# Layer 3 of a four-layer network on eight cores: order of the projection products, and who adds the experts' output

### Which function is being tuned?

```python
xn = _layernorm(x)
x = x + _L3_attn_ref(xn, ...) + _L3_ffn_ref(xn, ...)

def _mamba(x, W_in, W_conv, b_conv, W_x, W_dt, b_dt, A_log, Dp, W_out):   # once forward, once on the flipped sequence
    xp, z = jnp.split(x @ W_in.T, 2, axis=-1)                             # inner width 256 = 2 halves of 128
    xc = silu(conv(xp) + b_conv)                                          # 4 taps
    dt, Bm, Cm = jnp.split(xc @ W_x.T, [8, 8 + 16], axis=-1)
    dt = jax.nn.softplus(dt @ W_dt.T + b_dt)
    A = -jnp.exp(A_log)
    # scan over time: h = h * exp(dt A) + (dt xc) B ;  y = sum over 16 states of h C
    y = (y + xc * Dp) * silu(z)
    return y @ W_out.T
# _L3_attn_ref(x): return x + 0.5 * (y_fwd + y_bwd), where both branches read a layernorm of x

# _L3_ffn_ref: experts, each token goes to the one with the largest logit
for e in range(8):
    mask = (top1 == e)
    h = gelu(flat_x * mask @ W1[e] + b1[e])
    out = out + (h @ W2[e] + b2[e]) * mask
```

### What does the change do?

- The backward direction's `z` products come directly behind the four groups of `xp` products, before the masks, and its SiLU goes ahead of the forward one; the masks' four banks are now 2 to 5 instead of 2, 3, 6 and 7, so the masks wait until all `xp` are copied out.
- The backward `x` product moves ahead of the forward `dt` product. The fill ahead of the forward `x` has 2 products instead of 3 and waits for the backward `z`.
- TensorE adds the experts' output to bank 0, as a product with a doubled identity (made by ScalarE in the second half of the masks); GpSimd's addition into `x` is gone.
- TensorE gets 4 fills between the last-but-one and the last product of the sum over states, and 3 fills before the last two output products.

```diff
--- before.py
+++ after.py
@@ -2091,8 +2091,8 @@
 
         pe.wait_ge(self.in_out, CI * (i + 1))
         if i == 0:
-            pe.wait_ge(self.in_out, 2 * CI)
-            fill(self.k, pe, self.banks[5], 3)
+            pe.wait_ge(self.z_out, CI)
+            fill(self.k, pe, self.banks[7], 2)
         pe.wait_ge(self.xc_out, CI * (i + 1))
         if i == 0:
             pe.wait_ge(self.wx_out, 2 * len(self.DIRS))
@@ -2108,9 +2108,8 @@
     def tensor_dt(self, pe, i):
 
         pe.wait_ge(self.xdt_out, i + 1)
-        pe.wait_ge(self.in_out, 2 * CI)
         if i:
-            pe.wait_ge(self.z_out, CI)
+            pe.wait_ge(self.z_out, 2 * CI)
         for c in range(CI):
             pe.matmul(self.dt_bank(i, c), self.k.w(f"{self.DIRS[i]}dt")[0:DT_RANK, c * P:(c + 1) * P], self.xdt[i][:, :],
                       start=True, stop=True).then_inc(self.dt_in, 1)
@@ -2123,16 +2122,15 @@
         pe.wait_ge(norm.ready, norm.parts)
         self.tensor_in(pe, 0, 0)
         self.tensor_in(pe, 1, 0)
-        mix.tensor_masks(pe, 0)
-        mix.tensor_masks(pe, 1)
+        self.tensor_in(pe, 1, 1)
+        mix.tensor_masks(pe, 0, self.in_out)
+        mix.tensor_masks(pe, 1, self.in_out)
         self.tensor_x(pe, 0)
         pe.wait_ge(mix.mask_out, EXPERTS)
         self.tensor_in(pe, 0, 1)
+        self.tensor_x(pe, 1)
         self.tensor_dt(pe, 0)
-        self.tensor_in(pe, 1, 1)
-        self.tensor_x(pe, 1)
         self.tensor_dt(pe, 1)
-        pe.wait_ge(self.z_out, 2 * CI)
         fill(self.k, pe, self.banks[6], 5)
         pe.wait_ge(self.soft_out, 2 * CI)
         pe.wait_ge(self.rows_out, 2)
@@ -2167,10 +2165,14 @@
                 if j < self.NU - 1:
                     pe.wait_ge(self.hc1_out, j + 1)
                 else:
+                    mix.tensor_add(pe, banks[0])
+                    pe.wait_ge(self.dbu_out, self.NU)
+                    fill(k, pe, banks[1], 4)
                     pe.wait_ge(self.hc_last, 1)
                 pe.matmul(y, w("ident"), self.hc[:, j % self.HCS, 1, :], start=False,
                           stop=(n == N_STATE - 1)).then_inc(self.ysum, 1)
             yield
+        fill(k, pe, banks[1], 3)
         for c in range(CI):
             pe.wait_ge(self.gated, 2 + c)
             ins = self.tensor_out(pe, 1, c)
@@ -2192,7 +2194,7 @@
     def scalar_z(self, act, i):
 
         for c in range(CI):
-            act.wait_ge(self.in_z, CI * i + c + 1)
+            act.wait_ge(self.in_z, CI * (1 - i) + c + 1)
             act.activation(self.z[i][:, c, :], self.bank(i, CI + c), ACT.Silu).then_inc(self.z_out, 1)
 
     def scalar_xdt(self, act, i):
@@ -2208,13 +2210,13 @@
             for c in range(CI):
                 act.wait_ge(self.in_in, CI * i + c + 1)
                 act.activation(self.xp[i][:, c, self.PAD:self.PAD + T], self.bank(i, c), ACT.Copy).then_inc(self.in_out, 1)
+        self.scalar_z(act, 1)
         mix.scalar_masks(act, 0)
         self.scalar_x(act, 0)
         mix.scalar_masks(act, 1)
         self.scalar_xdt(act, 0)
+        self.scalar_x(act, 1)
         self.scalar_z(act, 0)
-        self.scalar_x(act, 1)
-        self.scalar_z(act, 1)
         self.scalar_xdt(act, 1)
         for i, d in enumerate(self.DIRS):
             for c in range(CI):
@@ -2335,7 +2337,7 @@
         self.gate(dve, 1, 0)
         self.gate(dve, 1, 1)
         dve.wait_ge(self.o_in, 1)
-        dve.wait_ge(mix.added, 2)
+        dve.wait_ge(mix.added, 1)
         done(dve.scalar_tensor_tensor(k.x[:, :], banks[0], 0.5, k.x[:, :], ALU.mult, ALU.add))
 
     def gpsimd_weights(self, pool):
@@ -2376,7 +2378,7 @@
             ys = self.ys[i][:, 0, :]
             pool.tensor_tensor(ys, ys, self.hc[:, h, 0, :], ALU.add).then_inc(self.sum_out, 1)
             if u == N_STATE - 1:
-                pool.wait_ge(self.z_out, CI)
+                pool.wait_ge(self.z_out, 2 * CI)
                 pool.wait_ge(self.sum_out, N_STATE)
                 pool.tensor_tensor(ys, ys, self.z[0][:, 0, :], ALU.mult).then_inc(self.gated_f, 1)
             yield
@@ -2403,6 +2405,7 @@
         self.cw_t = s.sb("chosen_t", [E, T], BF16)
         self.hid = s.sb("hid", [P, self.PAIR, NF, T])
         self.sel, self.mask = buffers[0], s.sb("mask", [P, E, T], mybir.dt.uint8)
+        self.twice, self.twice_out = s.sb("twice", [P, P]), s.sem("top_twice_out")
         self.cw_f, self.b2_t = s.sb("chosen_f", [E, T]), s.sb("b2_t", [E, P])
         self.lg_ps = y_bank[:, 0:NT * E].rearrange("p (t e) -> p t e", t=NT)
         self.loads = [s.sem(f"expert_load{i}") for i in range(self.SLOTS)]
@@ -2434,10 +2437,11 @@
             ins = pe.matmul(self.lg_ps[:, t, :], k.xn[:, t * P:(t + 1) * P], w("gate"), start=True, stop=True)
         ins.then_inc(self.lg_in, 1)
 
-    def tensor_masks(self, pe, half):
+    def tensor_masks(self, pe, half, in_out):
 
         if half == 0:
             pe.wait_ge(self.cw_out, 1)
+            pe.wait_ge(in_out, 2 * CI)
             for t in range(NT):
                 ins = pe.transpose(self.mask_ps[3][0:EXPERTS, t * P:(t + 1) * P], self.cw[:, t, :], self.k.w("ident"))
             ins.then_inc(self.turned, 1)
@@ -2489,6 +2493,12 @@
         if half:
             ins.then_inc(self.y_in, 1)
 
+    def tensor_add(self, pe, bank):
+
+        pe.wait_ge(self.y_out, EXPERTS)
+        pe.wait_ge(self.twice_out, 1)
+        pe.matmul(bank, self.twice[:, :], self.sel, start=False, stop=False)
+
     def tensor_bias(self, pe, bank):
 
         pe.matmul(bank, self.b2_t[:, :], self.cw_f[:, :], start=True, stop=False)
@@ -2501,6 +2511,8 @@
             act.activation(self.cw_f[:, :], self.mask_ps[3][0:EXPERTS, :], ACT.Copy).then_inc(self.cw_t_out, 1)
             act.wait_ge(self.turned, 2)
             act.activation(self.b2_t[:, :], self.mask_ps[2][0:EXPERTS, 0:P], ACT.Copy, scale=2.0).then_inc(self.cw_t_out, 1)
+        else:
+            act.activation(self.twice[:, :], self.k.w("ident"), ACT.Copy, scale=2.0).then_inc(self.twice_out, 1)
         for e in range(4 * half, 4 * half + 4):
             act.wait_ge(self.mask_in, e + 1)
             act.activation(self.mask[:, e, :], self.mask_ps[e % 4], ACT.Copy).then_inc(self.mask_out, 1)
@@ -2552,11 +2564,6 @@
 
         x = self.k.x[:, :]
         pool.tensor_tensor(x, x, self.k.xn[:, :], ALU.add).then_inc(self.added, 1)
-        for _ in range(self.outputs(EXPERTS - 1)):
-            yield
-        pool.wait_ge(self.y_out, EXPERTS)
-        pool.wait_ge(self.added, 1)
-        pool.tensor_tensor(x, x, self.sel, ALU.add).then_inc(self.added, 1)
         yield
 
 
@@ -2568,7 +2575,7 @@
         banks = [psum[:, i, :] for i in range(8)]
         buffers = (s.sb("norm_cen", [P, T])[:, :], s.sb("norm_sq", [P, T])[:, :])
         norm = Norm(k, s, "main", k.x[:, :], k.xn[:, :], banks[0], buffers=buffers, bank2=banks[1], spare=banks[4])
-        ssm, mix = StateSpace(k, s, banks, psum[:, 2:4, :], buffers), Top1Mixture(k, s, banks[4:6], banks[6], banks[2:4] + banks[6:8], buffers)
+        ssm, mix = StateSpace(k, s, banks, psum[:, 2:4, :], buffers), Top1Mixture(k, s, banks[4:6], banks[6], banks[2:6], buffers)
         with nc.Block() as block:
             @block.sync
             def _(sp):
```

### What did one profiled run look like?

How to read it: one execution, slowest core, us unless ns; L and a number is a source line. 1 busy time by engine, 2 the same in 40 slices (tenths; PEclk the granted TensorE clock), 3 DMA queues, 4 the chain that set the end, 5 groups by cost and what they waited for, 6 DMA issues and landing times. The chain is left out here.

```text
span 665.9 us, 7071 instructions; the slowest of 8 cores (659.3 to 665.9 us)
## 1 busy us (share of the span) xinstructions
PE 575.0 (86%) x1887; PEld 260.8 (39%) x1887; DVE 487.8 (73%) x980; ACT 340.3 (51%) x715; POOL 275.9 (41%) x268
## 2 busy tenths in 40 slices
PE   5878788898987988779999998998989889797985
PEld 2444343333543443344444544334552234232431
DVE  3798887657868788456778562695737799999994
ACT  0446688574567797323241212645615878646510
POOL 0472235333973454200000000331121499999994
PEclk9897697868986799897999999999997789989987
DMA  8950002221122124150131100000040246444330
GB/s 236 359 189 0 1 0 49 47 49 40 38 58 49 32 41 81 32 176 1 48 94 48 47 1 0 0 1 0 1 126 0 68 62 100 92 126 69 73 49 16
DMA packets 43271, 41.66 MB, mean 63 GB/s; under 512 B 35776, under 2 KB 36032, under 8 KB 42592
## 3 DMA queue, kind: packets, MB, share of 16 engines
q1 hardware_dynamic: 43232, 41.21, 25.4%
HBM read 32.48 MB, written 0.33 MB: 49 GB/s over the span
## 5 line engine op out<-in xcount | busy, mean ns | idle before, releaser
L2327 DVE TENSOR_TENSOR_SCAN s_ss_st<-s_ss_da,s_banks 128x512 f32<-128x512 f32 x64 | 74.5, 1205 | 0.8
L563 POOL TENSOR_SCALAR s_exps<-s_exps,s_inv 128x512 bf16<-128x512 bf16 x64 | 45.1, 712 | 59.4 <-DVE s_inv L633 59.4
L875 POOL TENSOR_TENSOR s_loc_work<-s_loc_work,s_loc_tot 128x384 f32<-128x384 f32 x32 | 27.9, 872 | 51.4 <-DVE s_loc_tot L1009 51.4
L616 DVE TENSOR_SCALAR_CACHE_REDUCE s_scores<-s_att_s 128x512 bf16<-128x512 f32 x64 | 43.5, 680 | 5.6 <-PE s_att_s L508 5.5
L284 POOL TENSOR_TENSOR s_sc_n_rstd<-s_sc_n_var,held_pack 128x4 f32<-128x4 f32 x3 | 3.0, 1007 | 99.8 <-DVE s_sc_n_var L278 99.8
L539 ACT ACTIVATE s_exps<-s_scores 128x512 bf16<-128x512 bf16 x64 | 39.8, 622 | 6.8 <-DVE s_scores L619 6.4
L2365 POOL TENSOR_TENSOR s_ss_hc<-s_ss_st,s_ss_cs 128x512 f32<-128x512 f32 x32 | 41.0, 1281 | 5.0 <-DVE s_ss_st L2327 4.6
L2487 PE MATMUL s_banks<-s_hid,s_experts 128*128 128x512 f32 x64 | 33.6, 651 | 8.6 <-DVE s_norm_cen L2549 8.6
L1412 DVE TENSOR_TENSOR s_hid<-s_gate,s_u_ps 128x512 f32<-128x512 f32 x32 | 22.0, 686 | 25.1 <-PE s_u_ps L1331 22.1
L549 ACT ACTIVATE s_junk_act<-s_exps 128x512 bf16<-128x512 bf16 x64 | 39.6, 618 | 0.1
L2370 POOL TENSOR_TENSOR s_ss_hc<-s_ss_st,s_ss_cs 128x512 f32<-128x512 f32 x31 | 39.4, 1271 | 0.0
(11 more groups left out here) (478 smaller groups left out, 1376.4 us busy)
## 6 DMA issues: line engine op xcount, KB each, us to landing
s_ss_cs<-held_c SPq DMA_DIRECT2D x32, 256.0 KB, 4.4
s_experts<-in_moe SPq DMA_DIRECT2D x8, 768.0 KB, 5.1
held_pack<-in_pack SPq DMA_DIRECT2D x1, 4947.5 KB, 39.9
s_experts<-in_moe SPq DMA_DIRECT2D x8, 512.0 KB, 6.3
held_pack_early<-in_pack_early SPq DMA_DIRECT2D x1, 3050.0 KB, 26.5
held_pack_early<-in_pack_early SPq DMA_DIRECT2D x1, 1357.0 KB, 9.1
held_packb<-in_packb SPq DMA_DIRECT2D x1, 1320.2 KB, 14.6
held_pack_early<-in_pack_early SPq DMA_DIRECT2D x1, 1024.0 KB, 17.2
```

What stands on the lines that cost most here:

```text
L563: pool.tensor_scalar(row, row, self.stat(self.inv, u), 1.0, ALU.mult, ALU.mult).then_inc(self.scaled, 1)
L616: dve.tensor_scalar(row, self.s_ps[u % 2][:, :], 1.0, MASKED, ALU.mult, ALU.max, accum_out=top).then_inc(self.s_copied, 1)
L2327: dve.tensor_tensor_scan(self.st[:, r, c, way], self.da[:, u % self.DEEP, c, way], self.dbu[:, c, way], 0.0, ALU.mult, ALU.add).then_inc(s ...
```

### What were the times without the change?

| | |
|---|---|
| time before, median of 3 runs | 673.65 us (667.45, 673.65, 687.94) |
| profiled execution, its own time | 667.74 us |
| its span, slowest core (cores 659.3 to 665.9) | 665.9 us |
| busy: PE, DVE, ACT, POOL | 575.0, 487.8, 340.3, 275.9 us |
| layer 3, from its first to its last instruction | about 488.2 to 663.8 us of the span |
| its projection stage, until the first `dbu` | 500.5 to 528.3 us |
| its loop, until the last scan ends | 528.3 to 653.9 us |
| after the last scan, until the store is issued | 653.9 to 663.5 us |
| granted clock of TensorE, 650 to 655 us | 1.00 (5.00 us, PE busy 2.90) |
| granted clock of TensorE, 655 to 660 us | 0.52 (5.00 us, PE busy 3.51) |
| granted clock of TensorE, 500 to 512 and 512 to 520 us | 0.78 and 0.80 |

### What was expected?

The prediction took VectorE to bound layer 3's loop, which would only shift. Gains of 1.8 us at the projection and 1.8 at the end made 3.6 off 667.7, about 664; allowing for upward spread, 666.5 us, range 661.5 to 673.

### Did it help?

The kernel now needs 0.52% less time.

The changed kernel takes 664.89 us (median of 20 runs), the kernel before 667.82 us in the same comparison. The ratio is 0.9948 with a 95% interval of 0.9926 to 0.997: 3.5 us faster, between 2.0 and 4.9. (The medians are of all runs; the ratio leaves out the runs in which one die ran at a lower clock.) The profiled execution spans 663.5 us on its slowest core, where 665.9 stood.

A forecast was written before the change was run, and what follows sets the result against it.

The forecast's parts named there:

- The backward x product and its split about 2 us earlier: Projection of layer 3: backward x ready 2.3 us earlier, at 520.3; its split starts near 520.7 instead of 522.56.
- All of it reaching the first unit: Start of layer 3's loop: the backward split's gain of 1.8 us arrives at the first unit, with no loss in the loop.
- A loop that only shifts, bound by VectorE: Loop of 32 units in layer 3: VectorE's products and scans are untouched, so it shifts as a whole.
- the term of 1.8 us that I put ahead of the loop: Projection of layer 3: the backward split starts near 520.7 us, a gain of 1.8 us.
- An end 1.8 us shorter by the clock that seven fills hold: End of layer 3: if the clock holds, the output products take 2.0 instead of 3.78 us, a gain of 1.8.
- the addition's removal alone gains little: End: without GpSimd's 1.26 us addition its sum is about 1.7 us earlier, but the second gate still comes at about 656.5.
- the forecast's own figure for the second gate: End: TensorE's product at 654.77 us takes 1.70 us, so the second gate would still come at about 656.5.
- Fills of about 0.4 us each: End, TensorE: four fills and the added product run from 652.9 to about 655.6 us; three more end near 657.9.
- The step that let the output products start where they did before: End: the last three fills finish near 657.9 us, where the output products start as before.
- 1.8 + 1.8: Gains claimed at layer 3's projection and end, 1.8 us each, summing to 3.6 us off 667.7.
- The median that I forecast: Whole kernel: about 664 us for the execution, stated as 666.5 us because the median's runs have spread upwards.

### Why the prediction's total was right and its main steps were not

The measured gain has two causes. The larger, 2.8 us of 3.9 in the mean of the cores, lies behind the last scan. GpSimd no longer adds the experts' output between its last units, so that the first of the last two gates (the products with `z`), which waits for GpSimd's sum, starts 2.0 instead of 3.3 us behind the last scan, and the output products start 1.2 us earlier. They are also 1.7 us shorter (1.9 instead of 3.6 us), because TensorE, whose idle gaps there became shorter, mostly kept its full clock: granted 1.00 from 655 to 660 us on the slowest core, where it was 0.52. The smaller cause, about 1.1 us in the mean (0.9 over three executions of either kind), is ScalarE's and TensorE's earlier start of the loop's work.

- **The backward x product and its split about 2 us earlier: right, by two misses that cancel.** A split is VectorE's cutting of a product into three bfloat16 parts. The forecast was that the backward split would start 1.8 us earlier, since 4.0 us of products leave and about 1.7 us come in ahead of the forward one. It started 1.86 us earlier on the slowest core of each execution (20.67 instead of 22.53 us behind `h`), and the forward split about 0.9 us later (15.52 instead of 14.62), not 1.7. But the forward split was to lose its stall of 0.4 us beside GpSimd and lost 0.8 us instead: two of its operations took 1.06 and 0.80 us instead of 0.68 and 0.41 while GpSimd's 1.94 us scaling of the backward direction's `xc` ran beside them.
- **All of it reaching the first unit: wrong.** The first `dbu`, the operation with which VectorE opens the loop, came 0.6 us later in the mean, not 1.8 us earlier (against the five cores of before that had it at 28.25 us, up to 0.3 us later on seven cores and 0.7 us earlier on one). The earlier softplus let GpSimd start its 2.34 us multiply of two SBUF operands just ahead of the end of VectorE's split, 0.03 us ahead of its last cast on the slowest core, and the cast took 2.59 us instead of 0.42; seven cores lost about 2 us in this cast and the eighth in the operation ahead of it. With only that multiply put behind VectorE's, the cast took 0.42 us on all cores, and the first `dbu` came 1.9 us earlier in the mean; the kernel's ratio to before was 0.992 (0.9889 to 0.995) instead of 0.9948 (0.9926 to 0.997), intervals that overlap, so that the 1.9 us rest on the timelines. The kernel before hid the same conflict on the other engine: its GpSimd multiply took 3.43 us, since VectorE's 1.23 us multiply had started 0.02 us before it. The Trainium skill, page "SBUF — State Buffer", section "Who interferes with whom", says that GpSimd's ports are VectorE's second pair, which a VectorE cast in a two-port mode contends for, that a VectorE operation with two SBUF inputs contends with GpSimd's reads, and that whoever issues first keeps the pair for its whole instruction while the other is blocked; both traces agree with it, and so does the kernel before with VectorE held back, where GpSimd's multiply started first and VectorE's took 2.19 us instead of 1.23.
- **A loop that only shifts, bound by VectorE: wrong.** The loop became 1.7 us shorter. In the kernel before, VectorE waited 0.74 us at the fifth unit for a product that TensorE could not reach, because TensorE had waited 2.27 us for ScalarE's first GELUs, which come behind 14 exponentials (8.69 us). With the softplus earlier, the exponentials and GELUs started 2.35 us earlier relative to `h`, and these waits went. That the early units were held from this side is shown by the kernel before with VectorE held back 2.2 us ahead of the first `dbu`: its loop was 2.2 us shorter, projection and loop together 153.94 us in both. So the term of 1.8 us that I put ahead of the loop did not come there. With the projection change alone, and the end of the kernel as before, projection and loop together gave 1.2 us, all of it in the loop.
- **An end 1.8 us shorter by the clock that seven fills hold: the clock's price right, its cause and the sum wrong.** The end became 2.8 us shorter, of which the clock is 1.7. The forecast said that the addition's removal alone gains little, as the output products would start where they did. But the first of the two last gates waited 2.50 us for GpSimd's sum (which came 1.3 us earlier, where 1.7 was forecast), and the forecast's own figure for the second gate, 656.5 us, lies 1.3 us ahead of where it stood (657.83). With the addition moved from GpSimd to TensorE in the kernel before, and no fills, the end took 4.8 us on five cores and 6.3 on three, 5.4 in the mean against 7.7: 2.3 us. The fills alone, in the kernel before, gave 1.6 us (6.1 instead of 7.7), all of it by the clock. The two overlap, as both keep the clock. The changed kernel without its fills took 4.77 us on all cores, with them 4.85 in the mean: there the fills had nothing left to hold in these executions, and on four cores they delayed the output products by 0.25 us.
- **Fills of about 0.4 us each: mis-sized.** Four took 1.03 us and three 0.81 in the trace, not 1.6 and 1.3 as the forecast's times imply. The step that let the output products start where they did before, at 4.0 us behind the last scan, rested on that and on the gate; they started at 2.9.
- **The total.** I forecast 3.6 us and 3.5 were measured, because 1.8 + 1.8 stood for +0.6, -1.7 and -2.8: the first term was 0.7 us too large and the second 1.0 us too small. The three stretches give 3.9, inside the interval of 2.0 to 4.9. That the misses cancelled is luck, and the total does not confirm the forecast. The median that I forecast, 666.5 us, had 2.5 us for upward spread added; it came out at 664.89.

What stays open: how TensorE's clock level at the end is settled. With the addition moved to TensorE in the kernel before, the same idle gaps, 1.06 and 0.72 us, were followed by output products of 1.98 us on three cores and about 3.54 on three others, in one execution. GpSimd's missing addition and TensorE's added product were never tried apart, so their shares in keeping the clock are not shown.

### What carries over to other kernels?

When a chain of products is moved forward, follow every engine that it feeds, and not only the one on the path: here GpSimd, which came out ahead, started a multiply that stretched a cast on VectorE's critical path from 0.42 to about 2.5 us, and one wait on GpSimd gave back 1.9 us. A stage that looks bound by one busy engine (VectorE waited only some 1.9 us in 126 for TensorE) can still be held by another in its first units; delaying the busy engine by a known amount shows at once whether its time counts. At the end of a kernel, look first at the engine that the last wait names (here GpSimd, 2.50 us), then at the clock, and try the removal and the fills apart: here they gave 2.3 and 1.6 us alone and 2.8 together.

### What did the runs show of the hardware?

- VectorE's cast of 32x512 f32 to bf16 in SBUF takes 0.42 us alone and 2.46 to 2.62 us when a GpSimd multiply of 128x1024 f32 with two SBUF operands is running; the multiply then takes 2.34 us, or 2.67 where it started while the VectorE operation ahead of the cast still ran. A VectorE subtraction of 32x512 f32 in SBUF took 2.78 us beside it instead of 0.68. In the other order, with a VectorE multiply of two SBUF operands started 0.02 us earlier (1.23 us), GpSimd's takes 3.43 us. A VectorE multiply with one operand in PSUM took 1.22 us beside it, and GpSimd's 2.36.
- The granted clock was 1.00 between 650 and 655 us of the kernel before and 0.52 in the next 5 us; it fell behind an idle gap of 1.86 us, ahead of the next one of 1.49: the full level of 2.4 GHz and close to the lower one of 1.2. The same four output matmuls took 1.98 us at the one and 3.78 at the other. The Trainium skill, page "TensorE: Matmul & The Clock Gate", section "What's actually happening", has the throttled clock as the default that activity releases. That the end with fills alone ran at 1.98 us on all eight cores agrees with it.
